# Perceiver layer: rows of heads placed by DMA out of splits over 128 rows, output projections at other heads

## The diff under test

In each half, from the second unit on, ScalarE and VectorE split a bank of queries or keys in one instruction over all 128 rows, each into a staging tile (`q_st`, and for keys one half of `gel` and one of `tmp`), and SyncE issues four DMAs for each staged part that place the 32 rows of each head. SyncE also issues the DMAs for the stacked copies and the mask row, which GpSimd issued. The first unit's splits stay as they were. In the list the output projections stand behind the fourth and the eighth head (they stood behind the fifth and the sixth), the projections of queries and keys one head earlier, and the first split of contexts one head later; ScalarE waits there for the output projection that reads the old content. The biases come in a second layout, over 128 rows.

```diff
             if u:
-                plan += {0: [("v", u, 0), ("v", u, 1)], 1: [("x", u - 1, 1)], 4: [("o", u - 1, 0)],
-                         5: [("o", u - 1, 1)]}.get(h, [])
-            if h == 6:
+                plan += {0: [("v", u, 0), ("v", u, 1)], 1: [("x", u - 1, 1)], 3: [("o", u - 1, 0)],
+                         7: [("o", u - 1, 1)]}.get(h, [])
+            if h == 7:
                 plan.append(("x", u, 0))
-            if u < UNITS - 1 and h in (2, 3, 6, 7):
-                plan.append(("qk"[h in (3, 7)], u + 1, h // 4))
+            if u < UNITS - 1 and h in (1, 2, 5, 6):
+                plan.append(("qk"[h in (2, 6)], u + 1, h // 4))
...
+        q_put, k_put = [q_st[:, c, :] for c in range(2)], [gel[:, 1, :].bitcast(F32R), tmp[:, 1, :].bitcast(F32R)]
...
# SyncE
+                    if kind == "q" and u:
+                        sp.wait_ge(hi_done, s.job((kind, u, i)) + 1)
+                        for f in range(4):
+                            sp.dma_start(f32(lq[i][QH, f, :]), f32(q_put[0][f * DH1:(f + 1) * DH1, :])).then_inc(qh_put, 16)
+                        sp.wait_ge(ring_free, s.job((kind, u, i)) + 5)
+                        for f in range(4):
+                            sp.dma_start(f32(lq[i][QL, f, :]), f32(q_put[1][f * DH1:(f + 1) * DH1, :])).then_inc(ql_put, 16)
...
+                            sp.wait_ge(qh_put, PUT * (puts(s, u, i) + 1))
+                        sp.dma_start(f32(lq[i][QH2, :, :]), f32(lq[i][QH, :, :])).then_inc(stack_done, 16)
...
+                            sp.wait_ge(kh_put, PUT * (puts(s, u, i) + 1))
+                        sp.dma_start(f32(lk[i][KH2, :, :]), f32(lk[i][KH, :, :])).then_inc(stack_done, 16)
...
# GpSimd
-                    if kind == "k":
-                        pool.wait_ge(hi_done, s.job((kind, u, i)) + 1)
-                        pool.dma_start(f32(lq[i][QH2, :, :]), f32(lq[i][QH, :, :])).then_inc(stack_done, 16)
-                        pool.dma_start(f32(lk[i][KH2, :, :]), f32(lk[i][KH, :, :])).then_inc(stack_done, 16)
...
# ScalarE
+                        if u and not i:
+                            act.wait_ge(ring_full, s.job(("o", u - 1, 1)) + 1)
                         a_.activation(lc[0][:, i, :], csum[:, i, :], ACT.Copy).then_inc(ch_done, 1)
...
+                    if kind == "k" and u:
+                        if puts(s, u, i):
+                            act.wait_ge(kh_put, PUT * puts(s, u, i))
+                        act.wait_ge(ring_full, s.job(e) + 1)
+                        a_.activation(k_put[0], ring[s.bank(e)][:, :], ACT.Identity,
+                                      bias=pa[:, 2 * G1 + 2 + i:2 * G1 + 3 + i]).then_inc(hi_done, 1 + s.outputs_after(e))
...
# VectorE
+                    if kind == "k" and u:
+                        if puts(s, u, i):
+                            dve.wait_ge(kl_put, PUT * puts(s, u, i))
+                        dve.wait_ge(tmp_done, s.stage(("v", u - 1, 1)) + 3)
+                        lo_of(s, None, e, k_put[0], k_put[1], pa[:, 2 * G1 + 2 + i:2 * G1 + 3 + i])
...
# TensorE
                         if i % 4 == 0:
                             pe.wait_ge(ring_free, s.job(("k", u, i // 4)) + 5)
                             pe.wait_ge(stack_done, 48 * (s.h * 2 * UNITS + 2 * u + i // 4 + 1))
+                            if u:
+                                pe.wait_ge(ql_put, PUT * (puts(s, u, i // 4) + 1))
+                                pe.wait_ge(kl_put, PUT * (puts(s, u, i // 4) + 1))
```

More of the change, by code:

```diff
@@ L101 @@
 L1_JOBS = [e for e in L1_PLAN if e[0] not in "sx"]
-L1_QK = [e for e in L1_PLAN if e[0] in "qk"]
+L1_PARTS = [e for e in L1_PLAN if e[0] in "qk" and e[1] == 0]
+PUT = 4 * 16
+NPA = 2 * G1 + 4
 class Seg:
@@ L249, in build @@
         lnp = sb("lnp", [P, 2 * KD])
-        pa_raw, pc_raw = sb("pa_raw", [P, 2 * G1]), sb("pc_raw", [P, 2])
-        pa, pc = sb("pa", [P, 2 * G1]), sb("pc", [P, 2])
+        pa_raw, pc_raw = sb("pa_raw", [P, NPA]), sb("pc_raw", [P, 2])
+        pa, pc = sb("pa", [P, NPA]), sb("pc", [P, 2])
+        q_st = sb("q_st", [P, 2, SEQ], F32R)
         vr_raw, vrow = sb("vr_raw", [P, 2 * FEAT]), sb("vrow", [P, FEAT])
@@ L326, in build @@
         part_hi = sem("part_hi")
+        qh_put, ql_put, kh_put, kl_put = map(sem, ("qh_put", "ql_put", "kh_put", "kl_put"))
         stack_done, init_done, mask_st = sem("stack_done"), sem("init_done"), sem("mask_st")
@@ L341, in ln_of, with puts @@
             return s.h * LN_HALF + {0: 0, 1: 2, 2: 4, 4: 6}[s.phase] + p
+        def puts(s, u, i):
+            return (s.h * (UNITS - 1) + u - 1) * 2 + i
         def walk(eng, do):
@@ L361, in load @@
                 if g == WO:
-                    sp.dma_start(pc_raw[:, :], packs[src, :, 2 * G1:]).then_inc(ld[g], 16)
+                    sp.dma_start(pc_raw[:, :], packs[src, :, NPA:]).then_inc(ld[g], 16)
             def load_pa(n, src):
@@ L366, in load_pa @@
                     sp.wait_ge(pa_done, n)
-                sp.dma_start(pa_raw[:, :], packs[src, :, 0:2 * G1]).then_inc(pa_ld, 16)
+                sp.dma_start(pa_raw[:, :], packs[src, :, 0:NPA]).then_inc(pa_ld, 16)
             def load_set(n, src):
@@ L387, in load_ctx, with load_sets, l1, load_next @@
                 sp.dma_start(dst, ctx[h, p * TP:(p + 1) * TP].rearrange("t p n -> p t n")).then_inc(ctx_ld[p], 16)
+            def load_sets(h, first, last):
+                with sp.Fori(first, last) as n:
+                    load_set(n + h * W_HALF, n)
+            def l1(s):
+                def load_next(g, k):
+                    load(g, s.n + k, SET_L1 + k)
+                sp.wait_ge(mask_done, s.h + 1)
+                alone(sp)
+                sp.dma_start(f32(mask_row), mask_raw).then_inc(mask_st, 16)
+                for kind, u, i in L1_PLAN:
+                    if kind == "q" and u:
+                        sp.wait_ge(hi_done, s.job((kind, u, i)) + 1)
+                        alone(sp)
+                        for f in range(4):
+                            sp.dma_start(f32(lq[i][QH, f, :]), f32(q_put[0][f * DH1:(f + 1) * DH1, :])).then_inc(qh_put, 16)
+                        sp.wait_ge(ring_free, s.job((kind, u, i)) + 5)
+                        alone(sp)
+                        for f in range(4):
+                            sp.dma_start(f32(lq[i][QL, f, :]), f32(q_put[1][f * DH1:(f + 1) * DH1, :])).then_inc(ql_put, 16)
+                    if kind == "k":
+                        b = u % HB
+                        sp.wait_ge(hi_done, s.job((kind, u, i)) + 1)
+                        sp.wait_ge(mask_st, 16 * (s.h + 1))
+                        alone(sp)
+                        if u:
+                            for f in range(4):
+                                sp.dma_start(f32(lk[i][KH, f, :]), f32(k_put[0][f * DH1:(f + 1) * DH1, :])).then_inc(kh_put, 16)
+                            sp.wait_ge(ring_free, s.job((kind, u, i)) + 5)
+                            alone(sp)
+                            for f in range(4):
+                                sp.dma_start(f32(lk[i][KL, f, :]), f32(k_put[1][f * DH1:(f + 1) * DH1, :])).then_inc(kl_put, 16)
+                            sp.wait_ge(qh_put, PUT * (puts(s, u, i) + 1))
+                            alone(sp)
+                        sp.dma_start(f32(lq[i][QH2, :, :]), f32(lq[i][QH, :, :])).then_inc(stack_done, 16)
+                        sp.dma_start(f32(lk[i][MASK_AT:MASK_AT + 1, :, 0:SEQ]),
+                                     f32(mask_row[:, b * SEQ:(b + 1) * SEQ]).unsqueeze(1).broadcast_to([1, 4, SEQ])
+                                     ).then_inc(stack_done, 16)
+                        if u:
+                            sp.wait_ge(kh_put, PUT * (puts(s, u, i) + 1))
+                            alone(sp)
+                        sp.dma_start(f32(lk[i][KH2, :, :]), f32(lk[i][KH, :, :])).then_inc(stack_done, 16)
+                    if kind == "c":
+                        k = 2 + u // HB
+                        if (u, i) == (0, 3):
+                            load_next(WO, 1)
+                        if u % HB == 3 and i == 0:
+                            load_next(WQ, k)
+                            load_pa(s.n + k, SET_L1 + k)
+                        if u % HB == 3 and i == 2:
+                            load_next(WK, k)
+                        if u % HB == 3 and i == 5:
+                            load_next(WV, k)
+                        if (u, i) == (HB + 1, 3):
+                            load_next(WO, 2)
@@ L389, in _, with load_half @@
+            def load_half(h, last):
+                n, k = h * W_HALF + SET_L1 + 1, SET_L1 + 1
+                load_sets(h, 1, k)
+                load(WQ, n, k)
+                load(WK, n, k)
+                load_pa(n, k)
+                load(WV, n, k)
+                l1(only("l1", h))
+                load(WO, n + 2, k + 2)
+                load_sets(h, k + 3, last)
             pro = only("pro", 0)
@@ L400, in _ @@
             load_x(0, 1)
-            with sp.Fori(1, W_HALF - 1) as n:
```

(62 more changed lines are left out.)

## The program it belongs to

```python
h = concat([x, latents], axis=1)                       # 512 keys per batch entry
q = (latents @ q_w + q_b).reshape(b, 256, 16, 32)
kv = (h @ kv_w + kv_b).reshape(b, 512, 16, 32, 2)
kmat, v = kv[..., 0], kv[..., 1]
attn = einsum('bkhd,bnhd->bhkn', q, kmat) / 32
attn = where(mask, attn, -inf)                         # mask over the first 256 keys
attn = softmax(attn)
out = einsum('bhkn,bnhd->bkhd', attn, v).reshape(b, 256, 512)
out = rmsnorm(out @ out_w + out_b + latents) * w
out = gelu(out @ mlp_w1 + mlp_b1) @ mlp_w2 + mlp_b2 + latents
```

## Where the time went without the edit

| | before |
|---|---|
| median of 3 runs, us | 3497.09 |
| the profiled execution's own time, us | 3496.54 |
| its span, us | 3494.7 |
| TensorE matmul busy, us (share of the span) | 3303.2 (95%) |
| VectorE busy, us | 2065.7 (59%) |
| ScalarE busy, us | 1705.9 (49%) |
| GpSimd busy, us | 1389.3 (40%) |
| mean granted clock of TensorE | 0.991 |

### One profiled run, no edit

How to read it: one execution, slowest core, us unless ns; L and a number is a source line. 1 busy time by engine, 2 the same in 40 slices (tenths; PEclk the granted TensorE clock), 3 DMA queues, 4 the chain that set the end, 5 groups by cost and what they waited for, 6 DMA issues and landing times.

```text
span 3494.7 us, 55546 instructions
## 1 busy us (share of the span) xinstructions
PE 3303.2 (95%) x19648; PEld 2882.8 (82%) x19648; DVE 2065.7 (59%) x3568; ACT 1705.9 (49%) x3681; POOL 1389.3 (40%) x1495
## 2 busy tenths in 40 slices
PE   7999999999999988889999999999999999888899
PEld 6888888888878877777878888888888787777777
DVE  5555566555563388884265555665555624888832
ACT  3444444444443388773344444444444434787632
POOL 5333344333342255453153434444343423554521
PEclk9999999999999999999999999999999999999999
DMA  3111111111111211112221101111110122111111
GB/s 108 50 33 48 33 48 31 43 39 34 47 34 58 78 30 41 25 34 85 78 77 33 49 27 45 36 37 48 33 48 28 40 63 70 28 41 25 45 59 39
DMA packets 66910, 161.70 MB, mean 46 GB/s; under 512 B 22417, under 2 KB 22545, under 8 KB 65745
## 3 DMA queue, kind: packets, MB, share of 16 engines
q1 hardware_dynamic: 59136, 135.77, 12.7%
q0 software_dynamic: 7632, 24.06, 2.8%
HBM read 138.68 MB, written 8.39 MB: 42 GB/s over the span
## 4 chain that ended last, share of the span: by engine, by line
PE 78%; DVE 12%; ACT 5%; POOL 2%; issue 2%; DMA 0%; ACTq 0%; SPq 0%; DVEq 0%; POOLq 0%
PE ring L1338 68%; PE ring L1358 5%; PE scores L1338 4%; DVE arena L1262 4%; ACT probs L705 2%; DVE nms L973 2%; DVE nm L971 2%; PE ring L1606 1%; ACT arena L879 1%; POOL hT_lo L474 1%; DVE arena L938 1%; POOL probs L490 1%; DVE res L967 1%; DVE tmp L962 1%; DVE tmp L951 0%
## 5 line engine op out<-in xcount | busy, mean ns | idle before, releaser
L1338 PE MATMUL ring<-w_hi,arena 128*128 128x512 f32 x2176 | 737.9, 398 | 33.0 <-DVE arena L1262 19.8
L457 POOL TENSOR_TENSOR w_lo<-w_raw,w_hi 128x1024 fp32r<-128x1024 f32 (+1 forms) x224 | 507.2, 2269 | 356.0 <-ACT w_hi L683 355.7
L474 POOL TENSOR_TENSOR arena<-tmp,arena 128x512 fp32r<-128x512 f32 x160 | 209.8, 1311 | 898.5 <-ACT arena L700 898.5
L490 POOL TENSOR_SCALAR probs<-probs,rc 128x256 f32<-128x256 f32 (+1 forms) x768 | 412.3, 552 | 364.2 <-DVE rc L977 363.7
L705 ACT ACTIVATE probs<-scores,nms 128x257 f32<-128x257 f32 (+1 forms) x768 | 411.5, 541 | 255.5 <-DVE nms L973 250.1
L1338 PEld LDWEIGHTS ring<-w_hi,arena 128*128 128x128 f32 x2176 | 412.3, 189 | 124.1 <-issue 28.1
L1338 PE MATMUL ring<-hT_hi,w_hi 128*128 128x512 f32 (+1 forms) x1280 | 473.8, 370 | 7.0 <-POOL hT_lo L474 3.4
L1338 PE MATMUL ring<-hT_hi,w_lo 128*128 128x512 f32 (+1 forms) x1280 | 471.9, 369 | 0.0
L1338 PE MATMUL ring<-hT_lo,w_hi 128*128 128x512 f32 (+1 forms) x1280 | 471.7, 369 | 0.0
L1338 PE MATMUL ring<-w_lo,arena 128*128 128x512 f32 x1088 | 430.1, 395 | 0.0
L967 DVE TENSOR_TENSOR res<-ring,res 128x512 f32<-128x512 f32 x416 | 285.2, 686 | 226.4 <-PE ring L1338 219.0
(11 more groups left out here) (97 smaller groups left out, 6407.5 us busy)
## 6 DMA issues: line engine op xcount, KB each, us to landing
w_raw<-wsets SPq DMA_DIRECT2D x208, 512.0 KB, 3.6
vr_raw<-vrows SPq DMA_DIRECT2D x52, 256.0 KB, 3.8
arena<-arena POOLq DMA_DIRECT2D x32, 256.0 KB, 3.1
res<-x SPq DMA_DIRECT2D x16, 256.0 KB, 3.6
latents<-res POOLq DMA_DIRECT2D x4, 1024.0 KB, 4.8
arena<-arena POOLq DMA_DIRECT2D x32, 128.0 KB, 2.2
res<-latents POOLq DMA_DIRECT2D x4, 1024.0 KB, 6.1
out<-res SPq DMA_DIRECT2D x16, 256.0 KB, 2.0
```

The costliest lines, as they stand in the source:

```text
L457: ins = g.tensor_tensor(W[1][:, lo:lo + width], w_raw[:, lo:lo + width], f32(W[0][:, lo:lo + width]), ALU.subtract)
L474: g.tensor_tensor(dst_lo, src, f32(dst_hi), ALU.subtract).then_inc(tmp_done, 1)
L490: ins = g.tensor_scalar(dst[:, q, :], dst[:, q, :], rc[:, j, q:q + 1], 1.0, ALU.mult, ALU.mult)
L1338: ins = t_.matmul(dst, lhs[a], rhs[b], start=(k == 0), stop=(k == n - 1))
```

## Forecast, written ahead of the run

No engine is full in the second layer's attention; TensorE loses time where VectorE frees banks late. From 44 us of split waits (lower bound) to 91 us of idle share, plus other waits and the spread, it took 62 us: 3435 us, 3400 to 3468.

## Timing with the edit

The kernel now needs 1.2% less time.

The kernel after takes 3455.42 us, the median of 4 runs (3453.36 to 3456.87), against 3495.68 us before on the same chip, now the median of 4 (3494.0 to 3500.22). The ratio is 0.9882, with a 95% interval of 0.9865 to 0.99: faster by 1.2%, clear of noise.

A forecast was written before the change was run, and what follows sets the result against it.

The forecast's parts named there:

- The cost of the splits: In the second layer's attention, an instruction over 32 rows costs what one over 128 does: 748 ns for 512 elements on VectorE.
- some 8 us a unit: VectorE's time got back in a unit of eight heads of about 45 us, from one split instruction in place of four.
- The size: Gain in the second layer's attention, taken as 62 us between a lower bound of 44 us and an upper of 91.
- the 44 us called the lower bound: TensorE's wait behind VectorE's splits, 3.1 us a unit over the 14 units whose splits change.
- the one on the order: Output projections spread over two distant heads put TensorE work where the softmax alone would set the pace; no separate size given.
- part of TensorE's other waits would go too: Waits for probabilities that come late because a split held ScalarE and VectorE go in part; no separate size given.
- The added DMAs stay off the path: Placing DMA, then stacked copy, about 3.1 us each, follow the split; first scores needing them stand about 20 us later.
- The strongest way to the other side: Placing DMAs queue on SyncE and land late; TensorE stands some 4 us more per group than it gains; slower: chance 0.06.
- Its figure of 3550 us: Kernel time if late placing DMAs cost TensorE some 4 us more than it gains in each of 28 groups of heads.

## Review

### Why the prediction was right or wrong

**The main cause.** The kernel became faster, 3495.68 to 3455.42 us, because one instruction over 128 rows takes the place of four over 32, and VectorE frees TensorE's bank in time. TensorE's wait behind these splits, 3.8 us of a unit of 43.65 us, fell to nothing. With the new splits alone, in the old order of the work, the kernel took 3476.16 us (ratio 0.9917); with the new order alone it took 3545.41 us (ratio 1.0109), and the wait behind the splits was 3.7 us a unit, about what it was before. So the splits are the gain, and the order by itself is a loss. Beside the new splits it still pays, because it gives SyncE the time for its new DMAs: a steady unit takes 40.17 us, against 40.7 to 42.0 us with the new splits in the old order.

**The cost of the splits: right.** The prediction said that an instruction over 32 rows costs what one over 128 costs. It measured 748 against 751 ns for 512 elements a row and 479 against 484 ns for 256. The Trainium skill, in "VectorE: DVE Perf Modes", section "Why `tensor_reduce` can't reduce along partition axis", says that "each of the 128 partition lanes is an independent pipeline"; these numbers agree. VectorE was to get back some 8 us a unit, and its busy time in a steady unit fell from 37.51 to 29.81 us.

**The size: 62 us forecast, 40 measured, less than the 44 us called the lower bound. The step that failed is the one on the order.** The prediction took TensorE's wait behind the splits over 14 units, 44 us, and added 18 us on two grounds: part of TensorE's other waits would go too, and spreading the output projections over two distant heads would put TensorE work where the softmax sets the pace. The runs show two terms that it had wrong, and they pull against each other. The splits were worth more: it read the wait as 3.1 us a unit from a window that begins 16 us ahead of the attention and holds the unchanged first unit, and a steady unit waits 3.8 us. With the new order in place before and after, the new splits took the steady unit from 45.68 to 40.17 us, 5.5 us. Of these, 3.7 are the wait behind the splits, 0.9 a wait for the bank that VectorE frees with its sum of a head's contexts, and 1.0 TensorE's own busy time, which nothing here explains. The order went the other way: with the old splits it took the unit from 43.65 to 45.68 us, because the wait for normalised probabilities grew from 0.2 to 2.2 us; in the kernel after it is 2.3 us, and with the new splits in the old order it was 0.8 us. A head with little work lets TensorE run ahead, and it then stands before the next transposes, for which VectorE, ScalarE and GpSimd in turn make the probabilities. Together a steady unit gained 3.5 us, which is 49 us in 14 units, not the 4.4 us that 62 us would need. That the forecast came as near as it did is in part luck: too small a gain from the splits stood beside a gain from the order where there was a loss.

**A wait that the prediction put at nothing.** The key projections stand one head earlier, and GpSimd made the low part of the next key weights at the old place. Once in each half TensorE stood 3.12 us for it, and the projection then ran with the granted clock at 0.50 or 0.66: that head (the work from one head's scores to the next head's) took 10.87 and 9.66 us instead of 5.15, 10 us together. With these weights split one head earlier both heads took 5.15 us and the attention stretches 618.4 us instead of 627.5. The whole kernel took 3449.42 us, 6.0 us less than 3455.42 and on another chip; in its profile the clock was lower in the work behind. These 10 us lead from 49 to 39. The two stretches as a whole shrank by 42.8 us; the 4 us more lie mostly in the last unit with splits of each half, which was 45.2 and 45.4 us long before and 40.2 after.

**The added DMAs stay off the path: right in the outcome, and wrong in the length of their chain.** The prediction had a placing DMA and a stacked copy, about 3.1 us each, and some 20 us for them. The placing DMAs landed in 1.8 to 2.0 us, but in the trace after the key projection ends at about 1319.2 us, SyncE issues eleven DMAs one after the other until 1327.5 us (four took 2.42 us to issue), and the first scores that need them start at 1331.14 us. That is 12 us of time, of which 8 go into waiting for the splits and issuing, and 3.6 are left for the last copy to land. What the time had to be, the old order shows: there TensorE stood 2.1 to 3.4 us a unit before these scores, and with four of the DMAs issued by GpSimd this wait was gone and the kernel took 3440.97 us (ratio 0.9831), with attention stretches of 614.6 us against 627.5 in the kernel after. The strongest way to the other side, placing DMAs that queue up on SyncE, was named rightly, and it is what the new order avoids. Its price was too high: one such wait a unit came, not two. Its figure of 3550 us does not follow from its words either: 4 us in each of 28 groups beyond the gain are 112 us above 3497, or 3609 us, and 3550 comes out only if the gain of 62 us is taken off.

**In the new order the place of the output projections decides most of the gain.** With them alone put back behind the fifth and sixth head, and everything else as after, the kernel took 3488.8 us (ratio 0.9967). The head behind each key projection was then empty for TensorE, the wait behind it was 1.77 us in place of 0.53, and in half of the steady units the granted clock fell after it, to 0.50 over 3 us where it fell furthest. These units took 43.0 to 44.6 us and the others 41.5 to 41.8, against 40.17. So the spread fills the gap that the earlier key projections open. Whether it would gain anything in the old order was not run.

**What stays open.** The old order with the output projections spread was not run, so what the earlier projections and the spread cost or give back one by one, against the old order, is only known for the two together. The new splits were always run with the DMAs for the stacked copies on SyncE, so what GpSimd gained by giving these up is not known apart. Why the clock behind the first attention stretch was 0.83 in one kernel and 0.99 in another wasn't tried, nor was why it fell behind some waits and not behind equal ones.

### What to carry to other kernels

Where several engines go through one list in order, look at one period of it, head by head, and at what ended each wait: taking one wait away shows the next, and a bound that counts only the wait removed is no lower bound. Ask of a DMA chain how long the issuing engine needs for its row of issues, not only how long one transfer takes, and find the first reader's start in the timeline. When a consumer is moved earlier, move every producer that was placed to meet it, and keep empty stretches of TensorE short: behind a wait of 2 us the clock can fall, and then the wait costs more than its length. When a change carries a reorder, run the reorder alone: here it was a loss of 2.0 us a unit, hidden under the gain of the splits.

### What the runs showed of the hardware

- A small DMA costs SyncE about 0.6 us to issue, at both sizes here: four of 32 KB took 2.42 us, and four of 64 KB too. The landing took 1.8 and 2.0 us. The Trainium skill, in "DMA: Bandwidth & Descriptors", section "Anatomy of one DMA — SWDGE (gpsimd) path", gives a fixed cost of about 2.0 us that does not scale with size, for GpSimd's path; SyncE's landings here are of that size. The section "Issuing engines are not separate DMA queues" of that page of the Trainium skill says that issuing on several engines saves only the sequencer's time, "which is usually small relative to the DMA itself". For one DMA here it is 0.6 us against 1.8 to 2.0 us of landing, but nineteen stand in one row for four heads, about 11 us of issuing, and moving four of them to GpSimd, which took 2.02 us to issue them, took a wait of up to 3.4 us a unit away.
- A wait of 2 to 3 us of TensorE between stretches at full clock can be followed by some microseconds at the lower level of 1.2 GHz, but is not always. With the weights' split late, a wait of 3.12 us was followed by 5 us at 0.50. With the output projections put back, equal waits of 1.77 us were followed by 3 us at 0.50 in two places and by 1.00 in others. With the splits alone, a wait of 3.15 us was followed by 0.57, and one of 3.39 us by 1.00. Where the waits were spread as 0.53, 0.53 and 1.24 us, with one of 1.51 us apart from them, the clock of the unit was 1.00. What decides between the two is not shown here.
